# Two transformer layers on eight cores: another order of the first LayerNorm, projections, splits and fetches

## The diff under test

It changes no arithmetic but which engine does some of the roundings and in what order. Opening: the two pieces of the first values come through ScalarE's DMA queue; VectorE takes the moments of all four token tiles before it splits the first; the first values start on half of the chunks; keys and query 0 are projected ahead of the second half of the values; the roundings and splits that ScalarE and VectorE did on query weights 1 to 3 and on query 0 go to GpSimd, and query weights 2 and 3 lie in a part of the attended buffer, so that they need not wait for a free pair. Steps: in step 0 the split of key weights 1 stands earlier; in step 1 GpSimd splits keys 1 and adds query 5 before it splits wo 1 and the value piece 2; the last output sum of the seventh group uses another PSUM bank. FFN: the weights of chunk 2 and half of chunk 3 are fetched before the constants of layer 1. Layer 1: a place index moves by one head, and the load of the exponential's table stands behind a copy.

```diff
--- before.py
+++ after.py
@@ -237,20 +237,17 @@
     return order
 
 
-FIRST_PROJECTIONS = [("values", 0), ("values", 1), ("keys", 0), ("query", 0), ("query", 1), ("query", 2), ("query", 3)]
+FIRST_PROJECTIONS = [("values", 0), ("keys", 0), ("query", 0), ("values", 1), ("query", 1), ("query", 2), ("query", 3)]
 FIRST_PIECES = [("wv", 0), ("wv", 1), ("wk", 0), ("wq", 0), ("wq", 1), ("wq", 2), ("wq", 3), ("wq", 4)]
 
-EARLY_PIECES = [("wq", 1)]
-HI_ON_ACT = [("wq", 2), ("wq", 3)]
+ON_ACT_QUEUE = 2
 PROJECTIONS = FIRST_PROJECTIONS + [x for n in range(HEADS0) for x in step_projections(n)]
 PIECES = FIRST_PIECES + [x for n in range(HEADS0) for x in step_pieces(n) + step_scans(n)]
 ROTATIONS = [x for x in PROJECTIONS if x[0] != "values"]
 PROJECTION_NO = {x: i for i, x in enumerate(PROJECTIONS)}
 PIECE_AT = {x: i for i, x in enumerate(PIECES)}
-PIECE_NO = {x: i for i, x in enumerate(y for y in PIECES if y not in EARLY_PIECES and y[0] != "scan")}
+PIECE_NO = {x: i for i, x in enumerate(y for y in PIECES if y[0] != "scan")}
 ROTATION_NO = {x: i for i, x in enumerate(ROTATIONS)}
-ADDED_ON_DVE = [("keys", 0), ("query", 0)]
-HI_NO = {x: i for i, x in enumerate(y for y in PIECE_NO if y not in HI_ON_ACT)}
 
 
 class Attention0:
@@ -296,10 +293,10 @@
         self.ps_proj, self.ps_out, self.ps_score, self.ps_turn = m.banks
 
         self.raw_in = [sem(f"raw_in{s}") for s in range(RAW_SLOTS)]
+        self.first_in = [sem(f"first_in{s}") for s in range(ON_ACT_QUEUE)]
         self.tables_k_in, self.tables_q_in, self.masks_in = sem("tables_k_in"), sem("tables_q_in"), sem("masks_in")
         self.zeros_set, self.wait_passed = sem("zeros_set"), sem("wait_passed")
         self.piece_hi, self.piece_split = sem("piece_hi"), sem("piece_split")
-        self.early_hi, self.early_split = sem("early_hi"), sem("early_split")
         self.scanned, self.largest_found, self.largest_in, self.flag_set = (
             sem(what) for what in ("scanned", "largest_found", "largest_in", "flag_set"))
         self.query_made, self.keys_made, self.values_made = sem("query_made"), sem("keys_made"), sem("values_made")
@@ -321,27 +318,36 @@
         elif what == "wk":
             hi, lo = (x[:] for x in self.wk)
         elif what == "wq":
-            hi, lo = (x[:, n % 2] for x in self.wq)
+            hi, lo = self.query_weights(n)
         else:
             hi, lo = (x[:, 2 * (n % 2):2 * (n % 2) + 2] for x in self.wv)
         src = self.raw[:, PIECE_AT[piece] % RAW_SLOTS, :]
         return src if what == "wo" else src.rearrange("p (c n) -> p c n", c=hi.shape[1]), hi, lo
 
+    def query_weights(self, n):
+
+        if n in (2, 3):
+            return [x[:, 1, n - 2, :].rearrange("p (c n) -> p c n", c=DC) for x in self.attended]
+        return [x[:, n % 2] for x in self.wq]
+
     def fetched(self, piece):
 
         c = PIECE_AT[piece]
-        return self.raw_in[c % RAW_SLOTS], 16 * (c // RAW_SLOTS + 1)
+        if c < ON_ACT_QUEUE:
+            return self.first_in[c], 16
+        slot = c % RAW_SLOTS
+        return self.raw_in[slot], 16 * (c // RAW_SLOTS + (slot >= ON_ACT_QUEUE))
 
     def split_of(self, piece):
 
-        if piece in EARLY_PIECES:
-            return self.early_split, EARLY_PIECES.index(piece) + 1
         if piece[0] == "scan":
             return self.scanned, piece[1] + 1
         return self.piece_split, PIECE_NO[piece] + 1
 
     def out_bank(self, g, t):
 
+        if (g, t) == (KV0 - 2, QT - 1):
+            return self.ps_proj[:, 1, :]
         if g < KV0 - 1:
             return self.ps_out[:, 0, :]
         return (self.ps_proj[:, 0, :], self.ps_proj[:, 1, :], self.ps_out[:, 0, :], self.ps_out[:, 1, :])[t]
@@ -368,9 +374,6 @@
             sp.dma_start(m.x[:, t, :], dram["x"][t * P:(t + 1) * P, :]).then_inc(m.x_in[t], 16)
             if t == 0:
                 sp.dma_start(m.ident[:], dram["ident"]).then_inc(m.ident_in, 16)
-            if t == 1:
-                fetch(0)
-                fetch(1)
         fetch(2)
         fetch(3)
         sp.dma_start(a.cos_k[:], dram["cos_k"]).then_inc(a.tables_k_in, 16)
@@ -394,12 +397,8 @@
 
             what, n = piece
             src, hi, lo = a.weights(piece)
-            if piece in HI_ON_ACT:
-                pool.wait_ge(a.early_hi, 2 + HI_ON_ACT.index(piece))
-                nc.gpsimd.tensor_tensor(lo, src, hi.bitcast(F32), ALU.subtract).then_inc(a.piece_split, 1)
-                return
             if what == "wq":
-                wait(pool, a.query_made, n - 1)
+                wait(pool, a.query_made, n - 3 if n < 6 else n - 1)
             elif what == "wk":
                 wait(pool, a.keys_made, n)
             elif what == "wv":
@@ -408,7 +407,7 @@
                 wait(pool, a.out_made, QT * (n // PER_KV - 1))
             pool.wait_ge(*a.fetched(piece))
             nc.gpsimd.tensor_copy(hi, src).then_inc(a.piece_hi, 1)
-            pool.wait_ge(a.piece_hi, HI_NO[piece] + 1)
+            pool.wait_ge(a.piece_hi, PIECE_NO[piece] + 1)
             nc.gpsimd.tensor_tensor(lo, src, hi.bitcast(F32), ALU.subtract).then_inc(a.piece_split, 1)
 
         def add_rotation(item):
@@ -431,14 +430,15 @@
 
         nc.gpsimd.memset(a.zeros[:], 0.0).then_inc(a.zeros_set, 1)
         pool.wait_ge(a.zeros_set, 1)
-        for piece in (("wv", 0), ("wv", 1), ("wk", 0), ("wq", 0)):
+        for piece in (("wv", 0), ("wv", 1), ("wk", 0), ("wq", 0), ("wq", 1), ("wq", 2)):
             split(piece)
         split_rotated(("keys", 0))
-        split(("wq", 2))
         split(("wq", 3))
+        split_rotated(("query", 0))
+        split(("wq", 4))
         add_rotation(("query", 1))
         split_rotated(("query", 1))
-        split(("wq", 4))
+        split(("wk", 1))
         add_rotation(("query", 2))
         split_rotated(("query", 2))
         for n in range(HEADS0):
@@ -446,20 +446,23 @@
             rotations = [x for x in step_projections(n) if x[0] != "values"]
             if 0 < n and n + QUERIES_AHEAD - 1 < HEADS0:
                 split_rotated(("query", n + QUERIES_AHEAD - 1))
-            if n != 1:
+            if n > 1:
                 split(pieces[0])
             if ("keys", n // PER_KV + 1) in rotations:
                 add_rotation(("keys", n // PER_KV + 1))
             if n == 1:
                 split(pieces[0])
+            if n == 1:
+                split_rotated(("keys", 1))
+                add_rotation(("query", n + QUERIES_AHEAD))
             for piece in pieces[1:]:
                 split(piece)
             if n == 0:
                 add_rotation(("query", 3))
                 split_rotated(("query", 3))
-            if ("keys", n // PER_KV + 1) in rotations:
+            if n > 1 and ("keys", n // PER_KV + 1) in rotations:
                 split_rotated(("keys", n // PER_KV + 1))
-            if n + QUERIES_AHEAD < HEADS0:
+            if n != 1 and n + QUERIES_AHEAD < HEADS0:
                 add_rotation(("query", n + QUERIES_AHEAD))
 
     @block.tensor
@@ -484,7 +487,7 @@
                 wait_bank(item)
                 pe.wait_ge(*a.split_of(("wq", n)))
             for c in chunks:
-                last = product(nc, bank(item), [w[:, n % 2, c, :] for w in a.wq], m.operand(c, 0, QT), c == 0, c == DC - 1)
+                last = product(nc, bank(item), [w[:, c, :] for w in a.query_weights(n)], m.operand(c, 0, QT), c == 0, c == DC - 1)
             if chunks[-1] == DC - 1:
                 last.then_inc(a.query_made, 1)
 
@@ -496,14 +499,15 @@
                 last = product(nc, bank(item), [w[:, c, :] for w in a.wk], m.operand(c, 0, QT), c == 0, c == DC - 1)
             last.then_inc(a.keys_made, 1)
 
-        def make_values(v, parts=range(2)):
+        def make_values(v, parts=range(2), chunks=range(DC)):
 
             item = ("values", v)
             if parts[0] == 0:
-                wait_bank(item)
-                pe.wait_ge(*a.split_of(("wv", v // 2 * 2 + 1)))
+                if chunks[0] == 0:
+                    wait_bank(item)
+                pe.wait_ge(*a.split_of(("wv", v // 2 * 2 + chunks[-1] // 2)))
             for k in parts:
-                for c in range(DC):
+                for c in chunks:
                     last = product(nc, bank(item)[:, k * 256:(k + 1) * 256], m.operand(c, 2 * (v % 2) + k),
                                    [w[:, c, :] for w in a.wv], c == 0, c == DC - 1)
             if parts[-1] == 1:
@@ -558,8 +562,12 @@
 
             pe.wait_ge(a.attended_split, PER_KV * g + heads[-1] + 1)
             pe.wait_ge(*a.split_of(("wo", PER_KV * g + heads[-1])))
-            if heads[0] == 0 and g < KV0 - 1:
+            if heads[0] == 0 and (g, t) == (KV0 - 2, QT - 1):
+                pe.wait_ge(a.rotation_scaled, len(ROTATIONS))
+            elif heads[0] == 0 and g < KV0 - 1:
                 wait(pe, a.out_added, QT * g + t)
+            elif heads[0] == 0 and t == 1:
+                pe.wait_ge(a.out_added, QT * g)
             elif heads[0] == 0 and t < 2:
```

(78 more changed lines are left out.)

## The program it belongs to

```python
# x: (2, 512, 512) float32; helpers and set-up left out
x = x + _L0_attn_ref(_layernorm(x), wq, wk, wv, wo)          # 32 heads of 128, 8 key/value heads
x = x + _L0_ffn_ref(_layernorm(x), gate_t, up_t, down_t, gate_s, up_s, down_s)   # 512 -> 1792 -> 512
x = x + _L1_attn_ref(_layernorm(x), w_qkv, b_qkv, w_out, b_out)   # 32 heads of 16, ALiBi, causal
x = x + _L1_ffn_ref(_layernorm(x), A, B, Wr)                 # 64 experts of rank 16, top 16

def _L0_attn_ref(hidden_states, wq, wk, wv, wo):
    ...
    q = q * cos + _rotate_half(q) * sin
    k = k * cos + _rotate_half(k) * sin
    k = jnp.repeat(k, GROUPS, axis=1)
    v = jnp.repeat(v, GROUPS, axis=1)
    scores = jnp.einsum('bhqd,bhkd->bhqk', q, k) / math.sqrt(HD)
    ...
    scores = scores * scale + causal     # key scale 0.5 / 1.5 / 1.0 by position
    probs = jax.nn.softmax(scores, axis=-1)
    attn = jnp.einsum('bhqk,bhkd->bhqd', probs, v)
    ...
    return attn @ wo.T

def _L0_ffn_ref(x, gate_t, up_t, down_t, gate_s, up_s, down_s):
    ...
    hidden = jax.nn.silu(gate_out) * up_out
    return hidden @ down_w.T
```

## Where the time went without the edit

| | |
|---|---|
| median of 3 runs | 589.16 us (587.55 to 646.33) |
| profiled execution, own time | 590.6 us |
| span of its slowest core (core 1) | 588.8 us |
| spans of all cores | 581.7 to 588.8 us |
| mean granted clock of the cores | 0.988, 0.988, 0.994, 0.997, 0.997, 0.994, 0.997, 0.994 |
| TensorE busy, core 1 | 562.7 us (96%) |
| VectorE / ScalarE / GpSimd busy | 398.1 (68%) / 358.4 (61%) / 285.8 us (49%) |

### Its profile

How to read it: one execution, slowest core, us unless ns; L and a number is a source line. 1 busy time by engine, 2 the same in 40 slices (tenths; PEclk the granted TensorE clock), 3 DMA queues, 4 the chain that set the end, 5 groups by cost and what they waited for, 6 DMA issues and landing times.

```text
span 588.8 us, 9812 instructions; the slowest of 8 cores (581.7 to 588.8 us)
## 1 busy us (share of the span) xinstructions
PE 562.7 (96%) x3208; PEld 467.1 (79%) x3208; DVE 398.1 (68%) x934; ACT 358.4 (61%) x875; POOL 285.8 (49%) x284
## 2 busy tenths in 40 slices
PE   7989799999999999999999999999999998979988
PEld 5777688888888888888888888888788777766666
DVE  4678667787787778877776677655655667357852
ACT  4466565676676566566556577856766754367840
POOL 5267975766775657676556674300444426300000
PEclk9999899999999999999999999999999998989999
DMA  8312253334253224343241340004887630365500
GB/s 237 129 54 55 72 143 95 85 90 144 72 146 106 72 73 126 92 123 109 71 126 37 96 120 3 17 2 130 228 246 236 184 113 1 111 178 138 170 2 18
DMA packets 36442, 62.60 MB, mean 106 GB/s; under 512 B 4748, under 2 KB 7948, under 8 KB 36263
## 3 DMA queue, kind: packets, MB, share of 16 engines
q1 hardware_dynamic: 36391, 61.96, 37.3%
HBM read 59.01 MB, written 2.88 MB: 105 GB/s over the span
## 4 chain that ended last, share of the span: by engine, by line
PE 74%; DVE 7%; ACT 6%; DMA 5%; POOL 4%; issue 2%; SPq 2%; DVEq 0%; ACTq 0%; POOLq 0%
PE banks L83 17%; PE banks L85 17%; PE banks L84 17%; PE banks L538 5%; PE banks L91 3%; PE banks L92 3%; DMA f_raw<-in_up 3%; PE banks L1578 2%; PE banks L1593 2%; PE banks L1710 1%; PE banks L549 1%; PE banks L1569 1%; PE banks L522 1%; ACT a_probs L1874 1%; POOL a_rotated L418 1%
## 5 line engine op out<-in xcount | busy, mean ns | idle before, releaser
L846 ACT ACTIVATE a_probs<-a_probs,a_least 128x512 f32<-128x512 f32 (+3 forms) x128 | 71.5, 559 | 68.3 <-DVE a_least L680 66.6
L418 POOL TENSOR_TENSOR a_rotated<-a_by_cos,a_by_sin 128x512 f32<-128x512 f32 x38 | 49.2, 1294 | 56.4 <-DVE a_by_sin L701 55.1
L687 DVE TENSOR_TENSOR a_probsT_lo<-banks,a_probsT_hi 128x512 fp32r<-128x512 f32 (+2 forms) x96 | 50.4, 554 | 30.3 <-ACT a_probsT_hi L861 30.0
L680 DVE CUSTOM_DVE_ANT_0 a_probs<-banks,a_causal 128x512 f32<-128x512 f32 (+2 forms) x96 | 50.5, 551 | 24.8 <-PE banks L85 24.7
L854 ACT ACTIVATE a_probs<-a_probs,a_inverse 128x128 f32<-128x128 f32 (+3 forms) x128 | 61.6, 552 | 8.6 <-DVE a_inverse L718 8.1
L861 ACT CAST a_probsT_hi<-banks 128x512 fp32r<-128x512 f32 (+2 forms) x96 | 42.8, 480 | 28.2 <-PE banks L538 28.0
L429 POOL TENSOR_TENSOR a_query_lo<-a_rotated,a_query_hi 128x384 fp32r<-128x384 f32 x31 | 31.5, 1015 | 52.4 <-ACT a_query_hi L876 52.4
L83 PE MATMUL banks<-xT_hi,a_wq_hi 128*128 128x512 f32 x128 | 55.5, 434 | 1.2 <-POOL a_wq_lo L399 1.1
L83 PE MATMUL banks<-a_wo_hi,a_attended_hi 128*128 128x512 f32 x128 | 52.6, 411 | 0.3 <-DVE x L706 0.3
L538 PE MATMUL banks<-ident,a_probs 128*128 128x128 f32 x320 | 51.7, 277 | 0.8 <-ACT a_probs L854 0.8
L85 PE MATMUL banks<-xT_hi,a_wq_lo 128*128 128x512 f32 x128 | 50.4, 394 | 0.0
(11 more groups left out here) (232 smaller groups left out, 1611.8 us busy)
## 6 DMA issues: line engine op xcount, KB each, us to landing
a_raw<-in_wq SPq DMA_DIRECT2D x32, 256.0 KB, 4.0
a_raw<-in_wo SPq DMA_DIRECT2D x32, 256.0 KB, 2.9
a_raw_whole<-in_gate SPq DMA_DIRECT2D x14, 256.0 KB, 3.1
a_raw_whole<-in_up SPq DMA_DIRECT2D x14, 256.0 KB, 3.2
a_raw_whole<-in_down SPq DMA_DIRECT2D x14, 256.0 KB, 3.0
f_raw<-in_gate SPq DMA_DIRECT2D x14, 256.0 KB, 5.4
f_raw<-in_up SPq DMA_DIRECT2D x14, 256.0 KB, 5.6
f_raw<-in_down SPq DMA_DIRECT2D x14, 256.0 KB, 4.7
```

The lines of the kernel that those rows point to most:

```text
L418: nc.gpsimd.tensor_tensor(a.rotated[:], a.by_cos[r % 2][:], a.by_sin[r % 2][:], ALU.add).then_inc(a.rotation_added, 1)
L680: nc.vector.tensor_tensor_reduce(out=a.probs[:, slot, at:at + w], in0=src, in1=a.causal[:, SEQ - w:SEQ], scale=-float(HD0) ** -0.5, scalar ...
L687: nc.vector.tensor_tensor(a.probsT[1][:, t % 2, 0:w], a.ps_turn[:, t % 2, 0:w], a.probsT[0][:, t % 2, 0:w].bitcast(F32), ALU.subtract).the ...
L846: nc.scalar.activation(tile, tile, ACT.Exp, bias=a.least[:, slot, i:i + 1], scale=-1.0, accum_out=a.total[:, slot, i:i + 1]).then_inc(a.ex ...
```

## Expected

The prediction took TensorE, busy 96% of the span, as the bound. Terms of 4 + 2 + 1.7 + 0.5 + 0.3 = 8.5 us off 589.2 gave 580.7 us, range 575.5 to 587.5.

## Measured

The edit saved 1.0% of the run time.

The changed kernel takes 583.39 us (median of 10 runs) against 589.37 us (median of 10) of the kernel before: ratio 0.9895, 95% interval 0.9881 to 0.9909. That is some 6 us, where 8.5 were forecast. Spans by core run from 577.7 to 582.0 us, before from 581.7 to 588.8. The slowest core is now core 6; before it was core 1.

What follows compares the result with a forecast made beforehand.

Steps and rivals of the forecast that it cites:

- That TensorE is the bound and that early gains last: Whole kernel: TensorE is busy 96% of the span and nearly dense behind the first score, so an earlier score should last.
- The opening: Before the first score: keys projected ahead of second values, last token tile normalised sooner; score 4 us earlier.
- the start of the keys: In the opening: the keys start near 14.5 us, where they started at 19.62 before.
- Step 1: 64 to 72 us: keys and GpSimd's query 5 addition before wo and wv; 2 us of 2.7 us idle back.
- The clock's term in step 1: Behind step 1's idle time: lowered TensorE clock costs 3.4 us; about half expected back, 1.7 us on the slowest core.
- The way to slower: Opening: value pieces on own queue delay tokens, TensorE idles, its clock falls; GpSimd delays later steps: 592 us.
- The FFN fetches: FFN entry: ScalarE waits 4.6 us for gate weights, TensorE is nearly dense; earlier fetches worth 0.5 us.
- The tail: End of the kernel: the table load moved behind a copy is worth 0.3 us.

## Review

### Why the prediction was right, and where its sum was off

The direction was right, and the time, 583.4 us for a forecast of 580.7, lies in the range. That the sum came this close is partly luck: three terms were too large and the FFN's was four times too small. The cause of the measured 6 us: the opening gives 2.8 us (end of head 0 at 48.9 instead of 51.6, mean of eight cores), the earlier fetches of FFN weights 2.0 us (first silu to last hidden split 71.9 instead of 73.9), GpSimd's order in step 1 1.1 us (head 1 to head 2 in 10.50 instead of 11.62), and the rest, from the last hidden split to the end, 0.4 us. Between the last head and the FFN 0.2 us are lost. The orders of the opening, the fetches and step 1 were each tested by undoing that one thing, all on a second chip; the move of roundings and splits to GpSimd, the other PSUM bank, the place index and the table load were not.

**That TensorE is the bound and that early gains last: right.** From head 4 to head 29 both kernels take 282.4 us, so what is won ahead of it reaches the end. TensorE is busy 96% in both.

**The opening, forecast at 4 us: the mechanism right, the size too large; 2.8 us.** The prediction let the keys start at 14.5 us because the last token tile would be normalised sooner, put four and a half projections behind them, and had the first score 4 us earlier. The projections were dense, 12.3 us. But the keys started at 17.4 us on the slowest core, and the score came at 29.75 instead of 31.01 us: 1.3 us earlier, 1.4 on the mean of eight cores. The other 1.4 us of the 2.8 arose behind the score, where the prediction had nothing: before, VectorE took up the first mask 2.0 us after the score began, with a rotation product of query 1 ahead of it in its list; after, 1.0 us, and 1.0 to 1.2 in every altered kernel too. What all of these share is that splits had moved from VectorE to GpSimd, which is the likely cause, but no run undoes it.

The term that was mis-sized is the start of the keys. The moments of the last token tile moved from 12.5 to 10.8 us, but from there to the end of its split it takes 5.0 us before and 5.7 after, so the split ended at 16.5 us, just 1.0 sooner; 14.5 us for the keys was out of reach. The value pieces on their own queue did take bandwidth from the tokens: the moments of the second tile started at 8.4 us instead of 6.4. But this can't be had otherwise by queues: with the pieces on SyncE's queue again the second tile came at 6.6 us, yet the second piece was split at 11.8 instead of 9.5 us, and the keys were rotated no earlier (20.2 us against 19.4 to 20.0). On core 1 the DMA share is 0.97 before and 1.00 after from 6 to 16 us, at 302 and 308 GB/s, so in these kernels the order of bytes changed and their sum hardly. The Trainium skill, page "DMA: Bandwidth & Descriptors", section "Issuing engines are not separate DMA queues", says that transfers started from different engines run on the same 16 DMA engines and interleave, and that another issuing engine saves only the time of issuing. The trace agrees: the first tile's moments went from 3.7 to 5.1 us when the pieces were issued beside it.

What did bring the opening forward is order. With the keys put behind all the values again, head 0 ended 1.8 us later; with the LayerNorm in its old order, 2.3 to 2.8 us later (last split at 19.2 instead of 15.9 us), once the runs are compared at the same granted clock; with the pieces on SyncE's queue, about 0.5 us, no more than cores scatter. These do not add up to 2.8 since each frees the same first score.

**Step 1, forecast at 2 us of idle time and 1.7 us of clock: 1.1 us in all.** The idle time was real, and its cause was the one named, GpSimd's late addition for query 5: with the old order alone put back the 2.71 us gap returned. But it cost just 1.2 us. GpSimd works nearly without a pause there after the change (3.92 and 3.84 us busy of two windows of 4 us, 3.16 and 3.72 before), and with keys and query 5 taken ahead of two weight pieces, TensorE waited 1.16 us for the split of the next query weights. Here the gap on TensorE that a full engine set was moved, and only partly closed by its order.

**The clock's term in step 1 was too large.** Before, the granted clock of core 1 stood at 0.52 and 0.63 for eight microseconds behind the gap; the prediction priced that at 3.4 us and expected 1.7 back on the slowest core. Up to the end of head 2 the clock cost nothing: from head 1 on that took 11.60 to 11.64 us on all eight cores. Heads 2 to 4 took 23.0 and 23.1 us on cores 0 and 1, where the clock was halved for 6.8 us, and 21.7 to 21.8 us on the six others, of which four had it halved for 3.4 us and two not at all. So the longer stretch cost 1.2 us, the shorter nothing that shows. With step 1 in the old order on the second chip it was the same: 23.7 us on the one core halved for 6.8 us, 22.4 to 22.6 on five halved for 3.4 us and on two at full clock. A likely reason, not isolated, is that TensorE was waiting for other engines there, and a slower product fills a wait. After the change the halved stretch is gone and heads 2 to 4 take 21.9 to 22.3 us: 1.1 us less on core 1, where the forecast was 1.7, and 0.3 more on the six cores that had lost nothing, so the mean stays at 22.1.

**The way to slower that the prediction named, tokens delayed by the value pieces' own queue and a halved clock, was half there.** Tokens did land late, and the clock did fall in the opening, on five of eight cores. On one of them it was back by 11.5 us and cost nothing; on four it stayed halved until 14.4 us or later, and from the last tile's moments to the keys' rotation they took 9.3 to 9.8 us instead of 8.96. With three more products of zeros the clock stayed at 1.00 on all cores and six of them took 8.95 to 8.99 us. On the mean that is 0.2 us (9.04 against 9.23); the landing of the tokens scatters by more, so the keys came no sooner (19.9 us against 19.4 and 19.6).

**The FFN fetches, forecast at 0.5 us: mis-sized; 2.0 us.** The prediction set ScalarE's 4.6 us of waits for gate weights against a TensorE that is nearly dense there (68.9 of 72 us busy on core 1, from 358 to 430 us), and took the average's word. On core 1 the transfer for chunk 2 was issued at 406.6 us, behind seven constants and two pieces of layer 1, and ScalarE waited 2.07 us for it with TensorE's next products behind. Issued at 384 us, it was there. Before, TensorE then stood idle for up to 2.3 us, depending on the core, and on two cores a granted clock of 0.50 followed for 3.4 us, which cost another 1.3 us (76.07 us for this stretch against 74.77 on a core with the same wait at full clock). With the fetches alone put back, on the second chip and without a halved clock there, chunk 2's hidden split came 2.4 us later and the last one 1.3.

**The tail, forecast at 0.3 us: about right.** From the last sum of the layer 1 attention to the first pick of the experts it took 5.49 us before and 5.25 after on core 1. No run isolates it.

### What to carry to other kernels

Measure a gain by the stage's own duration on several cores, from one landmark to the next: 1.1 us in 580 stood out clearly on eight cores that do the same work, where the total time of a noisier chip could not show it. Look at the granted clock of each core before such stages are compared: a stretch at 0.81 that fell at 20 us in some runs and at 36 us in another hid 1.0 us of one effect here. Idle time of the bounding engine can be worth less than its length when an engine that hardly pauses sets it. What a halved clock costs depends on where it falls: of three stretches of 3.4 us, one in the opening and one in step 1 cost nothing, and one in the FFN 1.3 us. A busy share of 96% over 72 us still hid a wait of 2 us that delayed all that followed: look for the one transfer that an engine's list stands still for. And a second DMA queue did not speed up an opening whose DMA engines were already full; it picked who came first.

### What the runs showed of the hardware that was not expected

A granted clock of 0.50 (the lower level, 1.2 GHz) cost nothing where it ended at 11.5 us, before most of the first projections (8.95 us from the last tile's moments to the keys' rotation, as at full clock), and 0.3 to 0.8 us where it lasted to 14.4 or 14.8 us; on core 1 TensorE had stood idle from 5.5 to 8.6 us, and the clock fell within that stretch, at 7.5. On the second chip a granted clock of 0.81 came at 20 to 24 us on all eight cores in five of six runs, with TensorE busy throughout (16.00 of 16.00 us from 20 to 36 on core 2 of one), and cost 1.0 us on the mean of eight cores. Two queues that run side by side from the start delayed the first 256 KB token tile from 3.7 to 5.1 us on average, and unevenly: from 4.1 us on two cores to 6.4 us on another in one execution, where the single queue had 3.4 to 4.3.
